# A six-layer decoder on one core: new merge orders of nine ways, new PSUM places and a new table of identity products

### What does this kernel compute?

```python
# x: [16, 256, 256], ctx: the same shape; each layer is followed by a residual and a LayerNorm
x = _layernorm(x + _L0_attn_ref(x, ...), axis=-1)            # 16 heads of 16, with rotary positions, softmax
x = _layernorm(x + _L0_xattn_ref(x, ctx, ctx, ...), axis=-1) # 8 heads of 32, mLSTM-like decays, no softmax
x = _layernorm(x + _L0_ffn_ref(x, ...), axis=-1)             # quantized: relu(gate)^2 * up, then down
x = _layernorm(x + _L1_attn_ref(x, ...), axis=-1)            # 16 heads of 16, softmax
x = _layernorm(x + _L1_xattn_ref(x, ctx, ctx, ...), axis=-1) # 16 heads of 16, softmax
x = _layernorm(x + _L1_ffn_ref(x, ...), axis=-1)             # relu(x W1 + b1) W2 + b2
```

### What does the change do?

The five orders in `TURNS`, the string `PLACES` and the string `FILL` are replaced; every digit count is the same as before (TensorE 1777 turns, ScalarE 1345, VectorE 966, GpSimd 240, the DMA-issuing SyncE 392; 1665 places). No instruction of real work is added or dropped, and the order within each way is kept. At the same index 673 of the 1777 TensorE digits, 572 of ScalarE's 1345 and 476 of VectorE's 966 are the same as before. The filling products fall from 149 at 115 places (at most 3 in a row) to 145 at 62 places (at most 9 in a row, four times). Odd banks are the first of a use 348 times in place of 536. In the SyncE order the setup way's first three steps (`first`, `raws`, `tables`) now stand ahead of every lane's step; before, `raws` stood behind the empty first steps of lanes 0 and 1, and `tables` behind lane 0's first stores and loads of its stacked heads.

```diff
 TURNS = {
     "pe": (
-        "0020020001122111113400000002303311130111021012001000030001130121112111211221222023322012303220222300"
...
+        "1021010020020132110403013000200311011123010320001100031000110111211121112212222032310223032220212203"
...
     "sp": (
-        "4104100000433111144022212223003331122234433000010111000122220001123333101114222300122320331011200005"
-        "3332122311116023332220327013333218122333000011110122220001010033233110112232020012233330112000053321"
-        "1223211116033222327001333331281322330000011110012222000011233330121121000322012233200005311133312211"
-        "13162203322220073313333811232233000011110010220221100033330211131002223321223333211523233768"),
+        "4440000001111114042222122333033031124442323300001101100020212200112333301111223220010223031113302000"
+        "3352213221111063332022301233337211822333000011110102220201100023133310112232000123202311230100031332"
+        "2252131110633232223010373332112323380000101110020201221001332330121121300202221330330200011533222101"
+        "31211163323222003133331123223300007111180010220202101013333012113020223321223333211322353768"),
 }
 
 PLACES = (
-    "3534017310760027256120462052307153025350325305362022504205702640242064202046246204526460175246062403"
-    "6104260630751540260472042520520463206412532621541052164206502645024164246020254215321573604206450626"
...
+    "0120120123023014236204652063506530562401624612724244012742426241305742024602630236403642036465026402"
+    "6420670240724560246040256062056026425601612561240402560426502650254026025702352063043046042640562060"
...
 )
 
 FILL = (
-    "2110100001200011020300320201020000000011000000000000100000000001000010000100100300000000000010100000"
-    "0000000000100000120020101200000000000012000000000000000000000000000000001002001000000011000100000000"
...
+    "9000000000000000009000000000000030500000000000300000000101000010000100000003000200000000000000000000"
+    "0000100000000000000020001200000002000000000000011000000000000000000000000000000000040003000000000000"
+    "0000000000000100000000000000000000000001000000000000000000000000000000000000000000000000000000000000"
...
+    "0000000000000000000000000000020000004000000000000000000000000000000000000000000000000001000800000004"
+    "0000000000000001000001100000000000030001000000000000000000000000000000000000000000010000000000000001"
+    "0000100000000000000000000000000000000000000000000000000000000000000000000000000000000000000000000000"
+    "0000000000000000000000000000000000000000000000000000000000000000000000000001000000000000000000000000"
+    "0000000000000000000000000000000000000000000000300300000000000000000000000000000000000000000010000000"
+    "0000009001006400000000000000000000000000000020000000000000000000000010000000000000000000000000000000"
+    "0000000000000000010000000000000000000000002000000000010000000000000000000000000000000000000000000000"
...
+    "0000000000000000000000000000000000000010000000000000000000000100000000000000000000000000010000001000"
+    "0000000000000000000000000001000000090000000010000000000000000000000000000000000000000000000000100000"
+    "0000000000000000000000000030000010000000000000000000000000000000000000000000000000000000000000000000"
+    "00000000000001000000000000000101000100000000000000000000000000000"
 )
```

More of the change, by code:

```diff
@@ L180 @@
-        "3211220001221323202121101303030310101002312312230022003313231021030031202211120011031331130311132210"
-        "3223122113000330013000122033203300323223003022032000022202231211321333302233103133112333120031110113"
-        "01212213221522211523133223232233221232223121333133313332331232222637373333688"),
-    "act": (
[L184 to L197, removed]
@@ L198 @@
-    "dve": (
[L199 to L208, removed]
+        "1021010020020132110403013000200311011123010320001100031000110111211121112212222032310223032220212203"
@@ new lines @@
+        "3001300020100032201301211111112001032031001333203303233303101121001212321221202220030210210030013333"
+        "3331030323230220320020003121002011002112103312133231130102311311212121213021230232000110210023221201"
+        "3223023203203203032300103021123001231031331312333120113131113032102302102100121300102022520035122322"
+        "1221120210331322213021133361320301303116203320233202132131230210330001320271102210300071303333122303"
+        "1231032013110312023801280211213012300232002001220332221013221321131111323030020121110301333210332303"
@@ new lines @@
+        "3232022020223121210212101330313130330013311200230223232103112330011112010011000012001223123303031310"
+        "1032112311122011223032213120302021002200120302223020322300302130032130213010032303133121331213303311"
+        "3310111012002130201112202221300032502210225223222102201002001313311332311031212302113263262113231031"
+        "3223301370331320312020070010300120322233123330113303203830311012111201128013203002332200003102320212"
+        "2312232313131313023013302001320213301110132123102220020223121002312302031301310113023302322130132213"
@@ new lines @@
+        "3123000320001001210001102211030310331213131110121232213121103122233320001021020100222202320301300020"
+        "2303201303230230203131133121301323203130013301220302110212301110322520012110521132122032203022021220"
+        "0021301133311210336123311136130122320333322133230122031320130101002217010373210333312130313803330231"
+        "1181120211102122003032003312230000123033012232122211112213123110101010301303233330330232201012121031"
+        "2102221030102222300210121331000333211210120023320002301332113203010031200112202103113310131133112023"
@@ new lines @@
+        "1223221101300030300310212023030023003020322230232023003122210333223132130332303130111302321331100321"
+        "11223111225222521311232133222233223232321332331331112333123323262237373333688"),
+    "act": (
+        "1200000124131123003220000003010300111011111111101020221022220221000102001032202101120111020301230333"
+        "1013333013320321013021122130212223123101323332300233210230020000323000232002332001310131230111113111"
+        "3132113221121022312202020220020003022300303223332013323113301301131100103101101330130200552213122221"
+        "2121122212213131213233322326602323030330002302302200003317703303331010103113101330010121112022100882"
+        "2210212012220121120311032023011230133320333123301320213020221312113231233033121311222332012300303001"
+        "0200123000123212303031101300111113103101332113222112202220022200020002320003302233323031323331013101"
+        "1031310010101113330210202201225523222122121211122121123132226633330323033330322020003770000031300133"
+        "3330101033303110111012110188202210002212210202221320313211103332032301320302113321020312100301222131"
+        "3233212331213231210213312123003000320000002032200331003111211103311131103133231122222021122000100020"
+        "0221023002203330223320330230333001030111331101002111025511213323222132222212111211102211311366022323"
+        "3332203302333200300020233003037710333311030133011311111108801002102210012001302221222111220133201102"
+        "1030133333102333201203210132012312021322131212123312320320002300002332030200130231100231232110031131"
+        "1011303111333113310120002000202220220230022203233033223033303322300231231330103111113121112255122222"
+        "213222331213213313132323331323222333773336688"),
@@ new lines @@
+    "dve": (
+        "1010200204110400130000310111114122124334324222222203031331003330010030100110002121001110101120210132"
+        "3210012200002000232311323223322311313212313113002110230322032232202220300013011010331333333311122121"
+        "1211200222323320022235005015130033303133313006221101006161122111117223237270202323002333282283030300"
+        "8131300310133100021201102210101212101032231200102332100213202310100232311131131113122333223300022203"
+        "2232202231131010000000133333313331112221211120023223222203230500015130005003033332321013311106611116"
+        "2271112227713322222003320833302283030833003131000330101022100121120011210021113230020120203231202020"
+        "1031321233133221131111333122101003032222332202223300001100001331333331332111122120102112220223202520"
+        "0305533000301010003332323313316116111261211122121373720033287203338222082230303313100330301011001011"
+        "0101212010112201031320020012120320231201020223111112321311321233330203320033220222232013110030130000"
+        "221333333333111202012112112333322223222525333333331512263377687868"),
@@ L209 @@
     "pool": (
-        "0021013230032112100110212323112003332200133221000302001111111322222233000033311102322133200331310113"
-        "3200222200300112113312112223230000333301021211323030222311033100201000033112122131222230033113033010"
-        "1122102232113302230133000120331122221333"),
+        "1002100211330122001331022102033231312033120011202203001233111112002230322333300110122102333021312030"
```

(48 more changed lines are left out.)

### Where does the old version spend its time?

How to read it: one execution, slowest core, us unless ns; L and a number is a source line. 1 busy time by engine, 2 the same in 40 slices (tenths; PEclk the granted TensorE clock), 3 DMA queues, 4 the chain that set the end, 5 groups by cost and what they waited for, 6 DMA issues and landing times.

```text
span 1582.3 us, 31123 instructions
## 1 busy us (share of the span) xinstructions
PE 1461.9 (92%) x12181; PEld 950.2 (60%) x12204; DVE 1139.9 (72%) x2007; ACT 984.7 (62%) x1749; POOL 289.1 (18%) x277
## 2 busy tenths in 40 slices
PE   8899989799998988999998898999999999998998
PEld 5455656466675654656765466555666656564657
DVE  5988988646468897865555888976655789986632
ACT  2567666565657856575455866765554686666662
POOL 4212120022221110112222120112122220210110
PEclk9999999999999999999999999999999999999999
DMA  8521224444322112453332021353523202144320
GB/s 262 163 55 42 64 61 129 146 98 120 101 67 68 52 57 61 134 115 107 101 95 74 16 61 45 91 139 89 141 68 94 68 21 59 57 114 115 108 41 27
DMA packets 128896, 139.48 MB, mean 88 GB/s; under 512 B 11378, under 2 KB 102258, under 8 KB 128754
## 3 DMA queue, kind: packets, MB, share of 16 engines
q1 hardware_dynamic: 128754, 137.50, 32.2%
HBM read 68.91 MB, written 42.99 MB: 71 GB/s over the span
## 4 chain that ended last, share of the span: by engine, by line
PE 44%; DVE 21%; issue 8%; ACT 8%; DMA 7%; POOL 1%; SPq 1%; DVEq 0%; ACTq 0%; POOLq 0%
PE psum L730 7%; DVE nm L1206 7%; PE psum L961 6%; PE psum L969 6%; PE psum L840 6%; DMA YX<-U 4%; PE psum L822 3%; PE psum L763 3%; PE psum L803 3%; PE psum L723 2%; DMA QK<-heads_dram 2%; ACT PB L1033 2%; PE psum L717 2%; DVE XO L1146 2%; DVE PB L1311 1%
## 5 line engine op out<-in xcount | busy, mean ns | idle before, releaser
L1206 DVE TENSOR_REDUCE nm<-psum 128x4 f16<-128x1024 f32 x384 | 454.5, 1222 | 118.7 <-PE psum L803 117.1
L1033 ACT ACTIVATE PB<-psum 128x1024 f32<-128x1024 f32 x288 | 287.8, 1024 | 97.8 <-PE psum L822 95.5
L840 PE MATMUL psum<-PB,V 128*32 128x256 f32 x2304 | 206.9, 389 | 7.4 <-ACT PB L1033 6.0
L803 PE MATMUL psum<-QK 48*128 48x256 f16 x1536 | 135.1, 275 | 32.0 <-DMA QK<-heads_dram 11.3
L1365 POOL TENSOR_TENSOR YX<-YX 128x512 f32<-128x512 f32 x48 | 61.0, 1271 | 566.9 <-ACT YX L1042 566.9
L1371 POOL TENSOR_TENSOR XO<-XO,row_b 128x512 f32<-128x512 f32 x80 | 102.4, 1286 | 284.5 <-ACT YX L1001 284.5
L822 PE MATMUL psum<-QK 49*128 49x256 f16 x1536 | 137.6, 274 | 14.5 <-DVE nm L1206 4.9
L961 PE MATMUL psum<-YX,W 128*128 128x256 f32 x512 | 120.0, 388 | 0.6 <-ACT YX L1001 0.6
L822 PEld LDWEIGHTS psum<-QK 49*128 49x128 f16 x1536 | 53.3, 95 | 108.7 <-issue 53.1
L803 PEld LDWEIGHTS psum<-QK 48*128 48x128 f16 x1536 | 56.7, 95 | 102.0 <-issue 51.1
L840 PEld LDWEIGHTS psum<-PB,V 128*32 128x32 f32 x2304 | 79.1, 110 | 64.3 <-issue 18.0
(11 more groups left out here) (172 smaller groups left out, 2680.6 us busy)
## 6 DMA issues: line engine op xcount, KB each, us to landing
QK<-heads_dram SPq DMA_DIRECT2D x96, 512.0 KB, 3.9
heads_dram<-U SPq DMA_DIRECT2D x288, 128.0 KB, 2.0
YX<-U SPq DMA_DIRECT2D x96, 256.0 KB, 4.1
XO<-in_x SPq DMA_DIRECT2D x16, 256.0 KB, 4.5
YX<-in_ctx SPq DMA_DIRECT2D x16, 256.0 KB, 4.1
out<-XO SPq DMA_DIRECT2D x16, 256.0 KB, 2.7
W<-in_w SPq DMA_DIRECT2D x2, 1024.0 KB, 8.3
heads_dram<-PB SPq DMA_DIRECT2D x4, 256.0 KB, 8.6
```

Source lines behind the costliest of these rows:

```text
L803: ins = pe.matmul(b[:, e * 512 + t * TOK:e * 512 + (t + 1) * TOK], QS[L][r, unit, t * P:(t + 1) * P], KS[L][r, unit, :], start=True, stop= ...
L840: ins = pe.matmul(b[SLOT * j:SLOT * j + SLOT, at:at + TOK], value(L, t, e, u), src, start=(t == 0), stop=(t == TT - 1))
L1033: act.activation(weights_of(L, unit), b[:, 0:1024], ACT.Exp, scale=HD ** -0.5)\
L1206: dve.tensor_reduce(nm[L][:, :, :, unit].rearrange("p t e -> p e t"), b[:, 0:1024].rearrange("p (e t k) -> p e t k", e=2, t=TT), AX.X, ALU ...
```

### How fast was the old version?

| what | value |
|---|---|
| time, median of 3 runs | 1586.03 us (1585.56 to 1591.34) |
| the profiled execution's own time | 1584.23 us |
| its span in the profile | 1582.3 us |
| mean granted TensorE clock | 0.988 |
| VectorE busy | 1139.9 us, 72% |
| ScalarE busy | 984.7 us, 62% |
| GpSimd busy | 289.1 us, 18% |
| HBM, read and written | 71 GB/s over the span |

### What was predicted before the run?

The prediction took TensorE to bound the kernel, busy 1461.9 of 1582.3 us. Its terms, fillers, clock, idle time, tables and first fillers, summed as 1586 - 1 - 6 - 4 + 3 + 1 = 1579 us, range 1563 to 1597 us.

### Did it help?

The edit saved 1.5% of the run time.

The changed kernel took 1564.33 us (1562.23 to 1565.58, 3 runs) against 1586.03 us: 21.7 us less by the medians. The ratio of the runs is 0.9847, with a 95% interval of 0.9808 to 0.9886, which makes it 24.3 us: with so few runs the two differ by a few us. The changed kernel is faster by about 1.5%.

A forecast was written before the change was run, and what follows sets the result against it.

The forecast's parts named there:

- the term of idle time: TensorE's 120 us of idle time over the span: the new merges were to recover some 4 us net.
- The start: Before the first score product: tables ahead of lane 0's heads charged 3 us, nine fillers before the first step 1 us.
- the strongest way to end slower: Start delays unhidden (9 us tables, 7 us fillers) and longer middle pauses taking back 6 us: near 1602 us.
- The clock: TensorE's low-clock stretches, about 19 us short of full-clock work: fillers only at long pauses and thinned waits return 6 us.
- The fillers: TensorE's filling products, going from 149 to 145: at most 2.6 us saved, counted as 1 us since they sit in waits.

### Why was the prediction wrong?

The direction was right and the size was not: 7 us of gain were forecast (1579 us) and 21.7 us measured (1564.33 us). That is inside the range of 1563 to 1597 us by 1.3 us, at its lower edge, but three times the forecast gain; it was within the range without the working being right.

- **The main cause** is that the new orders, together with PSUM places that suit them, have TensorE wait less for the engines that read its results. With all fillers removed from both kernels they are still 19.2 us apart (1603.57 and 1584.36 us; 15.4 us by the ratios). Gaps of TensorE that VectorE ended, after the first 60 us, add up to 46.3 us before and 20.5 us after, those that GpSimd ended to 10.0 and 2.4 us. The orders alone do not account for it: with places made by one rule for both kernels VectorE's gaps are 45.0 and 21.5 us, and yet the times are only 7.9 us apart (1584.62 and 1576.69 us).
- **The step that failed** is the term of idle time: the new merges were to recover some 4 us "net" of 120 us, and this was called the least certain term. TensorE's idle time fell by 19.8 us, of which about 5 us are product records missing before, so by about 15 us. After the first 60 us it fell by 25.3 us, or 20 without the missing records. The forecast took 120.4 us of idle time as a sum and guessed a share of it. The waits told more: single gaps of 5.7 us for GpSimd and 3.3 us for VectorE stood in them, each with a place and a cause.
- **One of those gaps is a misplaced step.** Two loads of 1 MB stood right ahead of a lane's heads in the DMA-issuing order, and TensorE waited 5.67 us and then ran a projection in 3.45 us instead of 1.89. With only these loads issued earlier the kernel before took 1578.75 us, a ratio of 0.9954 or 7.3 us (interval 3.5 to 11.1 us). With only these loads put back late the changed kernel took 1568.61 us, about 6.5 us more by the ratios (0.9888 against 0.9847), which alone is within the noise. So about a third of the gain is one digit of one order. The forecast looked at the setup loads at the start and missed the last of them.
- **The start** was charged with 4 us: 3 for the tables loaded ahead of lane 0's heads and 1 for nine fillers. The first score product came at 41.66 us instead of 37.37, and the lag was about 6 us at 60 us. The nine fillers moved the first transpose from 4.97 to 9.22 us, within the 7 us allowed for them. The size was near, and the strongest way to end slower, 16 us unhidden, did not come. The tables are smaller than the 2.4 MB that the forecast took: the four loads are 896, 512, 256 and 256 KB, 1.97 MB, so 7.5 us by its rate of 262 GB/s and not 9. And they do not simply delay: with them late again the changed kernel took 1573.58 us (ratio 0.9905), about 9 us more by the ratios. In that run's trace ScalarE, whose new order wants the tables early, waits 17.0 us for them, and TensorE 8.8 us for the copy behind. A load's place is right or wrong only with the order of the engine that waits for it.
- **The clock** was credited with 6 us. The mean granted clock went from 0.988 to 0.991: the low clock was granted for 37.7 us before and 29.1 us after, a shortage of 18.9 against 14.6 us of full-clock work. That is 4.3 us, somewhat under the term. At the start it went the other way, from 3.4 to 13.7 us at the low clock in the first 60 us, behind the wait of 10.0 us.
- **The fillers** were credited with 1 us for four products fewer. Their recorded time fell by 15.8 us, from 95.9 to 80.1, but much of it overlaps real products: the time in which TensorE ran fillers and nothing else fell by 4.8 us, from 75.8 to 71.0. That is more than the term. TensorE's busy time is nevertheless the same in the records (1461.9 and 1461.7 us), as the records missing before hide about 5 us of its busy time. The gain with no fillers in either kernel was most of the whole. That the table has to fit its orders is another matter: the old table put step by step on the new orders gave 1615.29 us, where no fillers gave 1584.36 us (ratios to the kernel before on the same chip 1.0172 and 0.9979).

What stays open: how the remaining two thirds of the gain split between orders, places and fillers. By one rule for places the two kernels are 7.9 us apart, without fillers 19.2 us (15.4 by the ratios), and by their own tables 21.7 us (24.3 by the ratios); no run has the new orders with the old places. Lined up by the products done, the new orders are about 9 to 14 us ahead at 303 us in all three of these pairs, but the lead grows after 1200 us, from 10 to 20 us, only where each kernel has its own places and fillers; why is not known. Nor is it shown by a run which further steps matter beside the loads. The 3.28 us wait for VectorE at 592 us is read from the trace, not tested.

### What carries over to other kernels?

When a change replaces whole orders, a share of the sum of idle time is no estimate. List the longest single waits on the limiting engine, look for what stands ahead of the awaited step on the engine or queue that serves it, and ask of each whether the new order still has it. A large load that nobody needs for long should not be issued right ahead of a small transfer that TensorE is about to need, and a table of fillers belongs to one order only: make it anew, or drop it, when the order changes. A sum of gaps by the engine that ended them tells where to look and not what is won: here it fell by 23.5 us between two kernels that were 7.9 us apart.

### What did the runs show of the hardware?

Beside a GpSimd operation, a VectorE operation can take over four times as long. Of the 192 tensor-scalar operations of 128x256 in the last step of the LayerNorm, the 168 with no GpSimd operation under way took 408 ns on average (381 to 416) before the change, and the 24 that overlapped one took 987 ns (402 to 1733). GpSimd's recorded times are rough, so which ones overlap is too. After the change 18 overlapped, and took 839 ns on average. The rows of that line, before and after (minimum, median, maximum in ns):

```profile
L1146 DVE TENSOR_SCALAR XO<-YX,mv,rstd x192: 381/408/1733, 90.7 to 1579.2; 128x256 f32<-128x256 f32 x192
```

```profile
L1147 DVE TENSOR_SCALAR XO<-YX,mv,rstd x192: 380/407/1517, 97.2 to 1559.2; 128x256 f32<-128x256 f32 x192
```

VectorE's busy time fell by 9.4 us (1139.9 to 1130.5) with the same 2007 instructions; this line gave 6.4 us of it (84.0 to 77.6). So fewer overlaps with GpSimd go with a few us less of VectorE's time. No run changed these overlaps alone. The Trainium skill ("SBUF — State Buffer", section "SBUF: two separate sides") says that VectorE, in an operation that needs it, and GpSimd take a shared pair of ports as an exclusive lock for the whole instruction, and the other blocks. The rows agree as far as they go: every case over 416 ns before the change overlaps a GpSimd operation, in 16 cases one of line 1371, and those take 1.29 us on average.
